# One more chunk of the experts' last stage split into fp16 parts, its remainder made by VectorE

### Which function is being tuned?

```python
router_scores = jax.nn.softmax(xt @ Wr + br, axis=-1)
fs = _grouped_routing_scores(router_scores)       # masked, divided by their sum
up = jnp.einsum('td,edh->teh', xt, Wup) + bup
gate = jnp.einsum('td,edh->teh', xt, Wgate) + bgate
h = jax.nn.silu(up) * gate * fs[:, :, None]
out = jnp.einsum('teh,ehd->td', h, Wdown) + fs @ bdown
...
x = x + gb * out
```

### Which lines change?

Chunks 4, 9 and 15 stay in fp32, the thirteen others are split. GpSimd makes the remainders of twelve of them, VectorE that of chunk 12, after it has weighted chunks 14 and 15 and ahead of the next pair's denominator. The split weights become 13 chunks wide, so the buffers lent from the same tile begin at column 1664 instead of 1536, and Wdown is loaded in three pieces of 4, 4 and 5 chunks, not four of 3.

```diff
@@ -52,8 +52,11 @@
     HALF = PAIRS * L
     CH = E * H // P
     SLOTS, GROUP, RING = 4, 2, 8
-    WHOLE = [3, 7, 11, 15]
+    WHOLE = [4, 9, 15]
     SPLIT = [k for k in range(CH) if k not in WHOLE]
+
+    OWN = 12
+    POOLED = [k for k in SPLIT if k != OWN]
     FIRST, DIGIT, DIGITS = 8, 7, 10
     TRIALS = FIRST + DIGIT * (DIGITS - 1)
     EC = P // H
@@ -96,7 +99,7 @@
 
 
         def lent(first, width, rows=P):
-            return sort_b[0:rows, 3 * PT + first:3 * PT + first + width]
+            return sort_b[0:rows, len(SPLIT) * P + first:len(SPLIT) * P + first + width]
         ws_sb = lent(0, N)
         sign_row, bo_rows = (lent(N + k * D, D, B) for k in range(2))
         gain_pair, rest = (lent(N + (2 + 2 * k) * D, 2 * D, rows) for k, rows in enumerate((B, 3 * B)))
@@ -214,6 +217,7 @@
         c_in, w_high, up_in, x0_in = (sem(n) for n in ("c_in", "w_high", "up_in", "x0_in"))
         rstd_ready, spo_step, bu_ready = sem("rstd_ready"), sem("spo_step"), sem("bu_ready")
         sorted_halves = sem("sorted_halves")
+        own_lo_ready = sem("own_lo_ready")
         whole_in, whole_ready = sem("whole_in"), sem("whole_ready")
         gate_ready, gated_up = sem("gate_ready"), sem("gated_up")
         up_done, gate_done, fsb_done, silu_done, weighted, hi_ready, lo_ready, down_done = (
@@ -277,7 +281,10 @@
 
         def wait_low(eng, i, k):
 
-            eng.wait_ge(lo_ready, i * len(SPLIT) + SPLIT.index(k) + 1)
+            if k == OWN:
+                eng.wait_ge(own_lo_ready, i + 1)
+            else:
+                eng.wait_ge(lo_ready, i * len(POOLED) + POOLED.index(k) + 1)
 
         def wait_slot_read(eng, i, k, first):
 
@@ -336,8 +343,9 @@
             sp_eng.wait_ge(x_in, 96)
             load_pair(4)
             sp_eng.dma_start(sort_a[:, CH * P:2 * CH * P], Wgate).then_inc(w_in, 16)
-            for n, k in enumerate(WHOLE):
-                sp_eng.dma_start(sort_b[:, 3 * n * P:3 * (n + 1) * P], Wdown[:, (k - 3) * P:k * P]).then_inc(w_in, 16)
+            for first, k in zip([0] + [k + 1 for k in WHOLE], WHOLE):
+                n = SPLIT.index(first)
+                sp_eng.dma_start(sort_b[:, n * P:(n + k - first) * P], Wdown[:, first * P:k * P]).then_inc(w_in, 16)
             sp_eng.wait_ge(x_in, 128)
             load_pair(5)
             sp_eng.dma_start(sel[:], sel_const).then_inc(w_in, 16)
@@ -503,7 +511,7 @@
 
             def experts(i, par, first=False, last=False, more=True):
                 for k in range(CH):
-                    if k in SPLIT:
+                    if k in POOLED:
                         low_part(pool, nc.gpsimd, i, k, lo_ready)
 
             run_experts(pool, experts)
@@ -981,6 +989,8 @@
                     V.scalar_tensor_tensor(act[:, k % RING:k % RING + GROUP, :].rearrange("p r t -> p (r t)"),
                                            low_banks[d % 2][:], 1.0 / FS_SCALE, h_back[slot],
                                            ALU.mult, ALU.mult).then_inc(weighted, GROUP)
+                    if d == 7:
+                        low_part(dve, V, i, OWN, own_lo_ready)
                     if d in (4, 5) and not first:
                         finish(i - 1, 1 - par, range(2 * (d - 4), 2 * (d - 4) + 2))
                     if d == 2 and first:
```

### What does the profiler show before the change?

One profiled execution on the slowest core, in us unless ns is written; L12 is line 12 of the kernel. 1 busy time (PEld: TensorE's weight loads), 2 busy tenths in 40 slices (PEclk: granted clock), 3 DMA queues, 4 the chain that ended last, 5 costly groups with the idle time before them and its releaser, 6 DMA issues.

```text
span 879.2 us, 15347 instructions
## 1 busy us (share of the span) xinstructions
PE 757.7 (86%) x3409; PEld 369.6 (42%) x3409; DVE 794.1 (90%) x1440; ACT 591.5 (67%) x1110; POOL 645.0 (73%) x579
## 2 busy tenths in 40 slices
PE   5888888589999999999999930056999999999998
PEld 3355555434444444444444410012444544444543
DVE  6999999789999999999999997998988888888864
ACT  3678787589999999999999930002545545545543
POOL 4455556569999999999999940000988888888886
PEclk9999999689999999999999975578999999999999
DMA  7410000025454545454555538400789889789830
GB/s 228 140 51 0 0 0 0 1 97 211 196 209 197 206 200 206 200 205 201 204 202 202 203 132 281 184 1 1 241 282 301 266 283 308 264 278 304 263 134 25
DMA packets 61666, 151.79 MB, mean 173 GB/s; under 512 B 6406, under 2 KB 27974, under 8 KB 61126
## 3 DMA queue, kind: packets, MB, share of 16 engines
q1 hardware_dynamic: 52646, 146.78, 46.5%
q10 hardware_dynamic: 8992, 4.71, 1.8%
HBM read 76.23 MB, written 71.30 MB: 168 GB/s over the span
## 4 chain that ended last, share of the span: by engine, by line
DVE 57%; PE 32%; issue 5%; ACT 3%; DMA 1%; DVEq 1%; POOL 0%; POOLq 0%; ACTq 0%; SPq 0%
DVE sort_a L686 19%; DVE high_banks L686 19%; PE low_banks L1399 6%; PE high_banks L1371 6%; PE high_banks L1376 5%; PE high_banks L1378 5%; PE high_banks L1377 5%; DVE sort_c L605 2%; DVE stat L588 1%; DVE state L626 1%; ACT exl L1092 1%; DMA sort_c<-sort_b 1%; PE low_banks L1237 1%; DVE rstd L657 1%; PE high_banks L1367 1%
## 5 line engine op out<-in xcount | busy, mean ns | idle before, releaser
L498 POOL TENSOR_TENSOR h_ring<-h_ring,s_scan 128x512 f32<-128x512 f32 x256 | 325.1, 1275 | 12.2 <-ACT h_ring L1123 5.6
L296 POOL TENSOR_TENSOR sort_b<-sort_a,sort_b 128x512 f16<-128x512 f32 x192 | 228.3, 1217 | 129.1 <-ACT sort_b L1155 127.0
L1155 ACT ACTIVATE sort_b<-sort_a 128x512 f16<-128x512 f32 x192 | 113.9, 624 | 130.9 <-DVE sort_a L981 119.9
L1117 ACT ACTIVATE s_scan<-low_banks,par 128x512 f32<-128x512 f32 x256 | 175.8, 687 | 1.0
L1123 ACT ACTIVATE h_ring<-low_banks,par 128x512 f32<-128x512 f32 x256 | 175.8, 687 | 0.8
L686 DVE TENSOR_TENSOR sort_a<-high_banks,sort_a 128x512 f32<-128x512 f32 (+21 forms) x181 | 169.7, 984 | 1.2
L686 DVE TENSOR_TENSOR high_banks<-high_banks,sort_a 128x768 f32<-128x768 f32 (+21 forms) x183 | 165.8, 934 | 1.7
L1399 PE MATMUL low_banks<-sort_c,sel 128*128 (+1 forms) x256 | 97.2, 382 | 5.7 <-DVE sort_c L931 3.3
L1291 PE MATMUL low_banks<-h_hi,up_hi 128*128 (+1 forms) x256 | 97.5, 381 | 0.7 <-ACT scores L1098 0.7
L1292 PE MATMUL low_banks<-h_lo,up_hi 128*128 (+1 forms) x256 | 97.5, 381 | 0.0
L1293 PE MATMUL low_banks<-h_hi,up_lo 128*128 (+1 forms) x256 | 97.5, 381 | 0.0
(11 more groups left out here) (248 smaller groups left out, 1265.1 us busy)
## 6 DMA issues: line engine op xcount, KB each, us to landing
gated_up<-h_ring SPq DMA_DIRECT2D x128, 512.0 KB, 2.6
h_ring<-gated_up SPq DMA_DIRECT2D x32, 512.0 KB, 4.4
h_hi<-gated_up SPq DMA_DIRECT2D x32, 512.0 KB, 4.5
h_lo<-gated_up SPq DMA_DIRECT2D x32, 512.0 KB, 4.9
xres<-in_x SPq DMA_DIRECT2D x32, 128.0 KB, 2.3
up_hi<-gated_up SPq DMA_DIRECT2D x8, 512.0 KB, 4.3
up_lo<-gated_up SPq DMA_DIRECT2D x8, 512.0 KB, 5.1
gate_hi<-gated_up SPq DMA_DIRECT2D x8, 512.0 KB, 5.3
```

The costliest lines, as they stand in the source:

```text
L296: ops.tensor_tensor(act_lo[:, k % RING, :], act[:, k % RING, :], act_hi[:, k % RING, :], ALU.subtract).then_inc(done, 1)
L498: nc.gpsimd.tensor_tensor(h, h, silu_up[:, k % 4, :], ALU.mult).then_inc(gated_up, 1)
L1117: A(silu_up[:, k % 4, :], bank[k % 2][:], ACT.Silu, bias=bup_c[:, k:k + 1], scale=1.0 / W_SCALE).then_inc(silu_done, 1)
```

### What were the times without the change?

| | |
|---|---|
| measured, median of 3 | 879.86 us (879.72 to 883.38) |
| the profiled execution | 881.02 us, span 879.2 us |
| PE busy, 650 to 850 us | 200.0 of 200 us, granted clock 1.00 |
| VectorE (DVE) busy, 650 to 850 us | 166.4 us |
| ScalarE (ACT) busy, 650 to 850 us | 100.1 us |
| GpSimd (POOL) busy, 650 to 850 us | 176.3 us |
| DVE waiting for PE at L981, 640 to 860 us | 30.3 us in 44 waits |
| POOL waiting for ACT at L296, 640 to 860 us | 23.8 us in 43 waits |

### What was expected?

The prediction took TensorE to bound the last stage, from about 615 us. TensorE's saving of 3.4 us, less 1.5 us hidden, against a 4.2 us push by VectorE's remainder gave +2.3 us: 882.0 us, range 876.5 to 886.0.

### Faster or slower?

Slower: a run takes 2.0% more time than it did.

The changed kernel takes 898.74 us (897.97 to 899.81, 3 runs) against 879.86 us: a ratio of 1.0203, 95% interval 1.0175 to 1.0231, about 18 us slower. (The ratio compares means, and one of the three runs before took 883.38 us; the medians lie 18.9 us apart.) The forecast was 882.0 us, range 876.5 to 886.0.

What follows compares the result with a forecast made beforehand.

Steps and rivals of the forecast that it cites:

- 0.60 us for the new remainder: VectorE's 128x512 remainder from SBUF, priced by the nearest two-operand operation: 0.68 us, the next starting after 0.60 us.
- The place: Even pairs, at the loop's turn: VectorE is already level with TensorE, so the remainder pushes by about 0.60 us, seven times.
- the push: Delay from the new remainder inside VectorE's unbroken run in even pairs: about 0.60 us, seven times, 4.2 us.
- Between the other pairs: Pairs not at the loop's turn: the remainder fits, as TensorE has over 0.5 us in hand.
- TensorE waits only for VectorE's weighted products: At the loop's turn, TensorE's next selector product starts only as VectorE's first product of the pair ends, at 728.89 us.
- TensorE's work falls by 3.4 us: Last stage: one chunk a pair moves from fp32 to split, saving 0.21 us over 16 pairs; 1.5 us of it lost.
- GpSimd was called 12% idle: Last stage: GpSimd has about 12% to spare, VectorE about 17%; GpSimd keeps its twelve remainders a pair.

### Why was the prediction wrong?

**The main cause.** The remainder that VectorE makes of chunk 12 has both its operands in SBUF and runs beside GpSimd's remainders. It waits there for GpSimd: each of the sixteen ended 0.55 us after the end of the GpSimd operation that was running when it began. So it took 1.42 us in the median, and 0.73 us at the shortest, in a stretch where TensorE is waiting for VectorE. With nobody making that remainder the kernel took 881.90 us, with it 898.74 us: 17 us of the 18. With one operand read from PSUM, at the same place and with the same semaphore, it took 0.66 us each time and the kernel 887.85 us. So some 11 us come from the meeting with GpSimd (its own stretched operations included, which no run separates), and 6 us from an operation of 0.66 us standing there at all.

That it is a wait and not slower work is shown by a run with the remainder cut to 32 columns: 0.92 us in the median and 0.23 us at the shortest, the same 0.69 us on top as for 512, and each of the sixteen ended 0.05 us after GpSimd's running operation. The Trainium skill, in "SBUF — State Buffer", section "Who interferes with whom", says that a VectorE instruction with two SBUF inputs contends with a GpSimd instruction that reads SBUF, and that one with at most one SBUF input, outside the 2-port perf modes, does not; its section "SBUF: two separate sides" calls the shared pair of ports an "exclusive lock", not a split of bandwidth. This case agrees on all three: 1.42 us with two operands in SBUF, 0.66 us with one, and an addition that doesn't depend on the length.

Point by point:

- *The prediction took 0.60 us for the new remainder, from another two-operand step of 512 columns (0.68 us, L905).* This is the step that failed, and most of the miss: the remainder took 1.42 us in the median. The L905 step was read at 728.75 us, and GpSimd was idle from 725.31 + 3.45 = 728.76 to 729.74 us, as its timeline in the kernel before shows (719 to 736 us):

```profile
725.31 3.45 POOL L296 TENSOR_TENSOR sort_b<-sort_a,sort_b 128x512 f16<-128x512 f32 x3 [0.35 <-PE high_banks L1378]
729.74 7.19 POOL L296 TENSOR_TENSOR sort_b<-sort_a,sort_b 128x512 f16<-128x512 f32 x6 [0.98 <-ACT sort_b L1155]
```

  So the row was a price with GpSimd resting. The trace of the kernel before held a warning, as the same step ranges from 681 to 1677 ns (min/median/max), and the one at L900 from 742 to 1522 ns:

```profile
L905 DVE TENSOR_TENSOR sort_c<-sort_c,scores x7: 681/681/1677, 631.2 to 824.9; - x6, 128x512 f32<-128x512 f32 x1
```

  With GpSimd's remainders cut to 32 columns VectorE's full one took 0.68 us and the kernel 877.53 us.
- *The place: VectorE is level with TensorE at the end of every even pair, where the loop turns, and a remainder there pushes the next pair by 0.60 us, seven times.* Right in kind, and near in size for an operation of the length assumed: with 0.66 us a pair over the loop's turn took 17.34 us, 0.74 us more than without it. The whole kernel took 6.0 us more, where the push was put at 4.2 us. This price holds beside a busy GpSimd, which lengthens VectorE's other steps too; with GpSimd's remainders cut short a remainder of 0.68 us in the same place left the kernel at 877.53 us.
- *Between the other pairs it was to fit into more than 0.5 us of slack.* Wrong at the real length. There the remainder lasted 1.41 us, TensorE's products stood 0.48 us apart instead of 0.22 us where they needed it (at 752.36 us), and a pair took 16.81 us instead of 15.84 us without the remainder. At 0.66 us it nearly fitted: 16.05 us.
- *TensorE waits only for VectorE's weighted products.* Left out: TensorE takes the remainder itself as an operand a few chunks later, and its weight loads waited 10.8 us for it from 640 to 870 us. With the 0.66 us version that wait is 0.2 us.
- *TensorE's work falls by 3.4 us, of which 1.9 us reach the end.* The fall is real: with GpSimd's remainders cut short the kernel gained 3.3 us. With GpSimd busy the regrouping alone (nobody makes chunk 12's remainder) gained nothing: 881.90 us beside 880.76 us. The pairs inside the loop body did gain 0.22 us each (15.84 us, not 16.06), but those over the loop's turn lost 0.44 us (16.60 us, not 16.16). VectorE's steps that choose and prepare the scores of later pairs (L900, L945, L903, L894, L896 and L905) took 5.86 us per two pairs before, and 6.62 us there (means of 1.26, 1.30, 0.96, 0.48, 1.94 and 0.68 us), as GpSimd's work now falls on other moments. That this 0.76 us is what hid the saving is read from the trace; no run isolated it.
- *GpSimd was called 12% idle.* True as an average, but it was no room for a thirteenth remainder: with all thirteen on it the kernel took 891.15 us, as 1.215 us each back to back is 15.8 us, a whole pair of TensorE.

With an operation of the length assumed the forecast would still have been too low: 887.85 us lies above its range of 876.5 to 886.0. Of the 16.7 us by which it missed, 10.9 us are the length of the remainder, some 3 us the saving of TensorE that did not arrive, and 1.8 us the push (most of the rest is the 0.9 us by which the kernel before differed between the two comparisons, 879.86 and 880.76 us).

### What carries over to other kernels?

The price of a VectorE operation with two SBUF operands has to be read where GpSimd runs: look at the longest as well as the median of its group, and at GpSimd's timeline beside the row. Here a remainder of 512 columns lasted until 0.55 us after the end of the GpSimd operation that was running, where alone it took 0.68 us. Before moving work to an engine with idle time, find the stretch in which that engine is level with the bottleneck, and price the operation by the case that will hold there: the same remainder cost TensorE nothing in the last pairs (15.86 us a pair, and 15.85 us without it), where VectorE had no scores left to choose. If work must go to VectorE beside a busy GpSimd, an operation that reads one operand from PSUM kept its own length here.

### What did the runs show of the hardware?

- A VectorE subtraction of 32 columns with both operands in SBUF lasted up to 1.17 us beside a running GpSimd operation, and 0.23 us at the shortest. It ended 0.05 us after GpSimd's operation each time, and one of 512 columns 0.55 us after. The profile counts the wait as busy time, so VectorE's busy share overstates its work.
- GpSimd waits too. Its operations that began while VectorE's remainder of 512 columns ran took 1.42 to 1.61 us, and 1.16 us where nothing met them; beside the remainder with one operand in PSUM they kept their 1.16 us.
- Even a step with one SBUF tensor (L894, 128x512, fp32) changes: 0.82 us before, where it began at 743.98 us during a GpSimd operation (743.34 to 744.51 us), and 0.48 us after, where GpSimd was idle (753.32 to 754.93 us). So moving GpSimd's work to other moments changes VectorE's durations.
